# Maxima sent from SBUF straight into the query stack, and a last stage in steps of one token tile

**Profiler page.** How to read it: one execution, slowest core, us unless ns; L and a number is a source line. 1 busy time by engine, 2 the same in 40 slices (tenths; PEclk the granted TensorE clock), 3 DMA queues, 4 the chain that set the end, 5 groups by cost and what they waited for, 6 DMA issues and landing times.

```text
span 151.2 us, 3396 instructions; the slowest of 8 cores (147.9 to 151.2 us)
## 1 busy us (share of the span) xinstructions
PE 142.8 (94%) x1222; PEld 116.6 (77%) x1222; DVE 113.7 (75%) x306; ACT 110.5 (73%) x222; POOL 78.9 (52%) x100
## 2 busy tenths in 40 slices
PE   6799979999999999999999999698999999999993
PEld 4488877898998998979666855374556989998882
DVE  2579757875798689978686676743788899999983
ACT  3157638274998396657989999299999979698650
POOL 8800999524699427999980520003900359357600
PEclk9999999999999999999999999999999999999999
DMA  5995133878000000000000000000000000000002
GB/s 93 117 357 213 42 83 88 224 263 275 9 0 0 4 0 2 5 9 7 0 0 4 0 0 13 11 2 4 0 4 0 0 0 4 0 0 2 4 0 69
DMA packets 3954, 7.22 MB, mean 48 GB/s; under 512 B 609, under 2 KB 2146, under 8 KB 3810
## 3 DMA queue, kind: packets, MB, share of 16 engines
q1 hardware_dynamic: 3522, 6.75, 16.0%
q10 hardware_dynamic: 416, 0.26, 0.6%
HBM read 5.11 MB, written 0.33 MB: 36 GB/s over the span
## 4 chain that ended last, share of the span: by engine, by line
PE 71%; ACT 7%; DMA 6%; DVE 4%; POOL 4%; issue 3%; SPq 2%; DVEq 0%; ACTq 0%; POOLq 0%
PE ps L506 15%; PE ps L572 6%; PE ps L483 6%; ACT probs L749 5%; PE ps L636 5%; PE ps L522 5%; PE ps L484 4%; PE ps L487 4%; PE ps L619 4%; PE ps L563 3%; PE ps L389 2%; DMA qk_st<-squares 2%; DMA scr_m<-mpt 2%; DMA qk_st<-scr_m 2%; PE ps L494 2%
## 5 line engine op out<-in xcount | busy, mean ns | idle before, releaser
L1035 DVE TENSOR_REDUCE smax<-ps 128x2 f32<-128x1024 f32 x32 | 38.3, 1222 | 15.3 <-PE ps L522 15.3
L749 ACT ACTIVATE probs<-ps 128x1024 f32<-128x1024 f32 x32 | 30.9, 1036 | 3.3 <-PE ps L563 3.0
L506 PE MATMUL ps<-w_sb,hid 128*128 128x128 f32 x256 | 31.6, 278 | 0.0
L506 PEld LDWEIGHTS ps<-w_sb,hid 128*128 128x128 f32 x256 | 29.7, 192 | 1.1 <-issue 0.7
L709 ACT ACTIVATE hid<-ps 128x512 f32<-128x512 f32 x32 | 18.7, 604 | 10.4 <-PE ps L487 9.6
L720 ACT ACTIVATE part_y<-ps,cw 128x128 f32<-128x128 f32 x64 | 18.2, 376 | 7.1 <-PE ps L506 4.2
L483 PE MATMUL ps<-x_hi,w_hi 128*128 128x256 f32 x64 | 20.1, 315 | 0.0
L878 POOL TENSOR_TENSOR z<-z,part_y 128x256 f32<-128x256 f32 x16 | 11.7, 732 | 14.3 <-ACT part_y L720 10.3
L484 PE MATMUL ps<-x_hi,w_lo 128*128 128x256 f32 x64 | 17.9, 279 | 0.0
L487 PE MATMUL ps<-x_lo,w_hi 128*128 128x256 f32 x64 | 17.9, 279 | 0.0
L572 PE MATMUL ps<-probs,v_aug 128*32 128x256 f32 x256 | 16.7, 384 | 0.0
(11 more groups left out here) (224 smaller groups left out, 296.7 us busy)
## 6 DMA issues: line engine op xcount, KB each, us to landing
c_second<-in_second SPq DMA_DIRECT2D x1, 1028.0 KB
w_sb<-in_w SPq DMA_DIRECT2D x1, 768.0 KB, 10.2
probs<-in_w SPq DMA_DIRECT2D x1, 512.0 KB, 8.8
qk_st<-scan SPq DMA_DIRECT2D x4, 128.0 KB, 3.0
qk_st<-scan SPq DMA_DIRECT2D x8, 64.0 KB, 2.4
qk_st<-squares SPq DMA_DIRECT2D x8, 64.0 KB, 2.7
probs<-in_v SPq DMA_DIRECT2D x1, 512.0 KB, 4.6
v_sb<-in_v SPq DMA_DIRECT2D x1, 512.0 KB, 6.7
```

The source lines that it names most:

```text
L506: i = e.matmul(bank[:, at_:at_ + P], slot[:, m * HS + t * P:m * HS + (t + 1) * P], w2_sb[:, 2 * (c % E0) + m, :], start=m == 0, stop=m == 1)
L749: a(probs[:, v % PROBS].rearrange("p (u c) n -> p u (c n)", u=2), pair_of("s", v), ACT.Exp, scale=float(HD) ** -0.5).then_inc(w.p_ok, 1)
L1035: e.tensor_reduce(smax[:, t, at_:at_ + HJ + 1:HJ], pair_of("unit", n), AX.X, ALU.max).then_inc(w.max_ok, 1)
```

**Timings so far.**

| | before |
|---|---|
| time, median of 3 runs | 152.47 us (152.12 to 153.68) |
| the profiled execution's own time | 152.99 us |
| its span, slowest core | 151.2 us (cores 147.9 to 151.2) |
| granted TensorE clock | 0.999 to 1.0 on every core |
| PE busy | 142.8 us (94%) |
| DVE busy | 113.7 us (75%) |
| ACT busy | 110.5 us (73%) |
| POOL busy | 78.9 us (52%) |
| share of the chain that ended last | PE 71%, ACT 7%, DMA 6%, DVE 4%, POOL 4% |

**Task.**

```python
# layer 0
scores = norm * jnp.einsum('hbqk,hbnk->hbqn', Q, K)
attn = jax.nn.softmax(scores, axis=-1)
heads = jnp.einsum('hbqn,hbnv->hbqv', attn, V)
out = jnp.einsum('hbqv,hve->bqe', heads, W_out)
# layer 1
h = jax.nn.gelu(jnp.einsum('bsf,gf->bsg', h, W1) + b1, approximate=False)
out = jnp.einsum('bsg,dg->bsd', h, W2) + b2
return x + out
# both
x = x + s * g
```

**Modification.**

- The pieces of the maxima no longer go through a scratch tensor in DRAM (one store, a wait, two loads for each half). Four transfers a half go from `mpt` in SBUF into the query stack, one for each group of four heads, and each pair of them has a semaphore of its own, which the first and the fifth `s` step of a half wait for.
- The negative and its remainder are formed in two VectorE instructions where there were three, and the maxima lie in another order so that the four transfers find their rows side by side.
- In the last stage the turn `gT` waits for the gelu of each tile of 128 tokens, its result is copied in two instructions a half, and `mlp` waits for each of them.
- The step lists are arranged anew in places, and PSUM banks with them.

```diff
 PE_ORDER = """
-    warm.0@4 warm.1@7 warm.2@4 tick.0@7 xs.0.0@7 tick.1@4 xs.0.1@0 warm.3@3 warm.4@5 tick.2@5 lg.0@7 zT@2 u.0.0@5
-    u.0.1@3 qk.0@6 u.0.2@2 qk.1@4 u.0.3@1 u.0.4@0 u.0.5@5 y.0.0@7 y.0.1@6 unit.0@3 unit.1@0 u.0.6@5 u.0.7@2 u.0.8@7
-    unit.2@3 unit.3@5 unit.4@1 y.0.2@0 u.0.9@3 u.0.10@4 unit.5@5 unit.6@1 u.0.11@3 y.0.3@7 unit.7@2 unit.8@5 y.0.4@4
...
+    warm.0@4 warm.1@0 warm.2@4 tick.0@2 xs.0.0@7 xs.0.1@0 tick.1@1 warm.3@3 warm.4@5 tick.2@5 lg.0@5 zT@0 u.0.0@5
+    u.0.1@3 u.0.2@2 qk.0@6 qk.1@7 u.0.3@1 u.0.4@0 u.0.5@5 y.0.0@7 y.0.1@6 unit.0@3 unit.1@0 u.0.6@2 u.0.7@5 u.0.8@7
+    unit.2@3 unit.3@5 unit.4@1 y.0.2@0 u.0.9@3 u.0.10@4 unit.5@6 unit.6@1 u.0.11@3 y.0.3@7 unit.7@2 unit.8@5 y.0.4@4
...
-    pv.3 s.5@6 unit.29@1 s.6@3 y.1.7@0 s.7@1 unit.30@3 s.8@5 pv.4@7 pv.5 pv.6 unit.31@3 s.9@0 pv.7 s.10@5 s.11@2
+    pv.3 s.5@6 s.6@3 unit.29@1 y.1.7@0 s.7@1 s.8@5 unit.30@3 pv.4@7 pv.5 pv.6 unit.31@3 s.9@0 pv.7 s.10@5 s.11@2
...
 DVE_ORDER = """
-    zs0.0 zs0.1 split0.0.0 w1lo.0 z0 w1lo.1 route_a.0 split0.0.1 w1lo.2 cut.0 cut.1 route_b.0 max.0 max.1 max.2 max.3
+    zs0.0 zs0.1 split0.0.0 w1lo.0 z0 split0.0.1 w1lo.1 route_a.0 w1lo.2 cut.0 cut.1 route_b.0 max.0 max.1 max.2 max.3
...
@@ -219,7 +219,6 @@
         hid = sb("hid", [P, RING, S])
         part_y = sb("part_y", [P, 2, NT, D])
         smax = sb("smax", [P, NT, H])
-        mneg = sb("mneg", [P, NT, H])
         mp = sb("mp", [P, NT, PIECES * H], F32R)
         mpt = sb("mpt", [PIECES * H, HALVES, HS], F32R)
         probs = sb("probs", [P, PROBS, 4, HS])
@@ -270,7 +269,6 @@
         scaled_b = folded_b[:, :, :].rearrange("p a (b g) -> p (a b) g", g=G1)
         sums = sums_b[:, :].rearrange("p (a g) -> p a g", a=2)
 
-        scr_m = nc.dram_tensor("scr_m", [HALVES, PIECES * H, HS], F32).ap()
 
         ps = psum("ps", [P, BANKS, S])
 
@@ -286,8 +284,7 @@
         v1_in, v2_in = sem("v1_in"), sem("v2_in")
         stored = sem("stored")
         stacked = tuple(sem(f"stacked_{j}") for j in range(HJ))
-        m_out = (sem("m_out_0"), sem("m_out_1"))
-        shifted = (sem("shifted_0"), sem("shifted_1"))
+        shifted = tuple(tuple(sem(f"shifted_{h}_{k}") for k in range(HJ // 2)) for h in range(HALVES))
 
 
         names = (
@@ -370,11 +367,9 @@
 
             for h in range(HALVES):
                 e.wait_ge(w.mpt_ok, h + 1)
-                e.dma_start(scr_m[h], mpt[:, h, :].bitcast(F32)).then_inc(m_out[h], 16)
-                e.wait_ge(m_out[h], 16)
-                src = scr_m[h].rearrange("(p g j) n -> p g j n", p=PIECES, g=RG)
-                for p in range(PIECES):
-                    e.dma_start(q_st[SPARE + 4 * p:P:32, :, span(h)].bitcast(F32), src[p]).then_inc(shifted[h], 16)
+                for j in range(HJ):
+                    e.dma_start(q_st[SPARE:P:32 // PIECES, j, span(h)].bitcast(F32),
+                                mpt[RG * PIECES * j:RG * PIECES * (j + 1), h, :].bitcast(F32)).then_inc(shifted[h][j // 2], 16)
 
             for h in range(HALVES):
                 e.wait_ge(w.out_ok, h + 1)
@@ -445,7 +440,7 @@
                 elif kind == "hida":
                     e.wait_ge(w.ga_ok, HT * (h + 1))
                 elif kind == "gT":
-                    e.wait_ge(w.gT_ok, h + 1)
+                    e.wait_ge(w.gT_ok, HT * (h + 1))
                 elif kind == "mlpa":
                     e.wait_ge(w.out_ok, h + 1)
 
@@ -556,8 +551,8 @@
                 if kind == "s":
                     v, pair = at[0], pair_of(*step)
                     h, q, kt = v // TILES2, v % TILES2 // NT, v % NT
-                    if q == 0 and kt == 0:
-                        e.wait_ge(shifted[h], 16 * PIECES)
+                    if q < 2 and kt == 0:
+                        e.wait_ge(shifted[h][q], 16 * 2)
                     for g, j in sorted(heads(q), key=lambda head: head[1]):
                         rows_ = slice(32 * g, 32 * g + 32)
                         i = e.matmul(pair[:, g % 2, j % 2 * HS:(j % 2 + 1) * HS],
@@ -638,9 +633,9 @@
                     if kind == "hidb":
                         i.then_inc(w.g_ps, 1)
                 if kind == "gT":
-                    e.wait_ge(w.ge_ok, HT * (h + 1))
-                    for c in range(2):
-                        for t in tiles(h):
+                    for t in tiles(h):
+                        e.wait_ge(w.ge_ok, t + 1)
+                        for c in range(2):
                             at_ = c * HS + t % HT * P
                             i = e.transpose(bank[:, at_:at_ + P], ga[:, t, c * P:(c + 1) * P], ident)
                     i.then_inc(w.gT_ps, 1)
@@ -654,8 +649,8 @@
                                  start=False, stop=False)
                 if kind == "mlp":
                     bank = bank_of("mlpa", h)
-                    e.wait_ge(w.gT_ok, h + 1)
                     for t in tiles(h):
+                        e.wait_ge(w.gT_ok, t + 1)
                         for c in range(2):
                             i = e.matmul(bank[:, t % HT * P:(t % HT + 1) * P], gT[:, c, t * P:(t + 1) * P], w2m[:, c, :],
                                          start=False, stop=c == 1 and t == tiles(h)[-1])
@@ -803,7 +798,9 @@
                         a(ga[:, t, :], ga[:, t, :], ACT.Gelu).then_inc(w.ge_ok, 1)
                 if kind == "gT":
                     e.wait_ge(w.gT_ps, h + 1)
-                    e.copy(gT[:, :, span(h)], bank_of("gT", h).rearrange("p (c n) -> p c n", c=2)).then_inc(w.gT_ok, 1)
+                    for t in tiles(h):
+                        e.copy(gT[:, :, t * P:(t + 1) * P], bank_of("gT", h).rearrange(
+                            "p (c t n) -> p c t n", c=2, t=HT)[:, :, t % HT, :]).then_inc(w.gT_ok, 1)
 
         @block.gpsimd
         def _(e):
@@ -1031,17 +1028,16 @@
                     n = at[0]
                     e.wait_ge(w.s1_ps, n + 1)
                     a, t, j = n % 2, n // ROUND_UNITS * HT + n // 2 % HT, n % ROUND_UNITS // 4
-                    at_ = 2 * HJ * a + j
-                    e.tensor_reduce(smax[:, t, at_:at_ + HJ + 1:HJ], pair_of("unit", n), AX.X, ALU.max
+                    at_ = RG * j + 2 * a
+                    e.tensor_reduce(smax[:, t, at_:at_ + 2], pair_of("unit", n), AX.X, ALU.max
                                     ).then_inc(w.max_ok, 1)
                 if kind == "neg":
                     h, = at
                     e.wait_ge(w.max_ok, ROUND_UNITS * (h + 1))
-                    m2 = mp[:, tspan(h), :]
-                    link(ts(mneg[:, tspan(h), :], smax[:, tspan(h), :], -1.0, None, ALU.mult))
-                    link(e.tensor_copy(m2[:, :, 0:H], mneg[:, tspan(h), :]))
-                    tt(m2[:, :, H:2 * H], mneg[:, tspan(h), :], m2[:, :, 0:H].bitcast(F32), ALU.subtract
-                       ).then_inc(w.mp_ok, 1)
+                    m2 = mp[:, tspan(h), :].rearrange("p t (x q) -> p t q x", q=PIECES)
+                    m1 = smax[:, tspan(h), :]
+                    link(ts(m2[:, :, 0], m1, -1.0, None, ALU.mult))
+                    stt(m2[:, :, 1], m1, -1.0, m2[:, :, 0].bitcast(F32), ALU.mult, ALU.subtract).then_inc(w.mp_ok, 1)
                 if kind == "mpt":
                     h, = at
                     e.wait_ge(w.mpt_ps, h + 1)
```

More of the change, by code:

```diff
@@ L81 @@
+    unit.2@3 unit.3@5 unit.4@1 y.0.2@0 u.0.9@3 u.0.10@4 unit.5@6 unit.6@1 u.0.11@3 y.0.3@7 unit.7@2 unit.8@5 y.0.4@4
     u.0.12@3 u.0.13@2 unit.9@5 unit.10@0 u.0.14@7 y.0.5@3 u.0.15@4 unit.11@5 unit.12@0 xs.1.0@2 y.0.6@7 lg.1@3 y.0.7@4
     u.1.0@0 u.1.1@3 unit.13@5 unit.14@1 u.1.2@7 u.1.3@4 y.1.0@0 unit.15@1 unit.16@5 u.1.4@7 u.1.5@4 u.1.6@2 u.1.7@1
-    v@7 xs.1.1@3 y.1.1@4 unit.17@1 unit.18@5 y.1.2@3 mpt.0@4 lg.2@7 u.1.8@2 u.1.9@6 y.1.3@0 y.1.4@1 unit.19@3 tick.3@5
+    v@7 xs.1.1@3 y.1.1@4 unit.17@1 unit.18@5 y.1.2@3 mpt.0@0 lg.2@7 u.1.8@2 u.1.9@6 y.1.3@5 y.1.4@1 unit.19@3 tick.3@2
@@ L84 @@
     u.1.10@6 u.1.11@7 unit.20@3 unit.21@0 u.1.12@6 u.1.13@5 u.1.14@2 unit.22@6 unit.23@4 s.0@0 y.1.5@3 warm.5@2
     unit.24@6 s.1@4 s.2@1 pv.0@0 unit.25@6 unit.26@3 pv.1 u.1.15@1 rows@2 unit.27@3 s.3@6 y.1.6@5 s.4@3 unit.28@1 pv.2
-    pv.3 s.5@6 unit.29@1 s.6@3 y.1.7@0 s.7@1 unit.30@3 s.8@5 pv.4@7 pv.5 pv.6 unit.31@3 s.9@0 pv.7 s.10@5 s.11@2
+    pv.3 s.5@6 s.6@3 unit.29@1 y.1.7@0 s.7@1 s.8@5 unit.30@3 pv.4@7 pv.5 pv.6 unit.31@3 s.9@0 pv.7 s.10@5 s.11@2
     s.12@0 mpt.1@4 pv.8@7 pv.9 s.13@3 s.14@5 pv.10 pv.11 cols@1 s.15@3 pv.12@0 pv.13 pv.14 pv.15 s.16@2 s.17@4 s.18@6
-    att.0@0 s.19@4 s.20@1 s.21@6 pv.16@3 pv.17 pv.18 pv.19 s.22@4 s.23@0 yT.0@7 pv.20@3 lg1.0@5 mag.0@4 s.24@6 s.25@0
@@ L89 @@
-    pv.21 pv.22 s.26@4 s.27@6 pv.23 pv.24@2 s.28@0 s.29@3 pv.25 pv.26 pv.27 s.30@0 q.0@5 s.31@3 pv.28@7 pv.29 pv.30
-    pv.31 att.1@5 f.0.0@6 f.0.1@1 f.0.2@3 warm.6@5 tick.4@4 y2.0.0@0 yT.1@3 f.0.3@2 mag.1@1 lg1.1@3 q.1@2 y2.0.1@4
+    att.0@0 s.19@4 s.20@1 s.21@6 pv.16@3 pv.17 pv.18 pv.19 s.22@4 s.23@0 yT.0@6 pv.20@3 lg1.0@5 mag.0@4 s.24@6 s.25@0
```

(19 more changed lines are left out.)

**Outcome.** New time over old: 1.0199, so slower.

The changed kernel is slower: 155.68 us (median; three of its four runs took 155.58 to 155.69) against 152.31 us for the kernel before, a ratio of 1.0199 with a 95% interval of 1.0124 to 1.0275.

The account below looks back on a forecast made before the run. Where the change acts first, the second half's scores were taken to wait on the maxima's store, gap and load back. Sum: 152.47 - 1.4 (transfers) + 0.2 (start), about 151.3 us, range 150.0 to 152.8.

Parts of the forecast that it names:

- The direct transfers: Before the second half's scores: one hop instead of store, gap and load back removes 1.4 us of TensorE's waiting.
- The new trip: First pair of the second half's transfers: 0.58 + 0.58 + 3.13, about 4.3 us, 2.1 us sooner than before.
- The last stage and the saved VectorE step: Last stage: copying by tile brings nothing forward, 0 us; the saved VectorE step lies beside the chain, 0 us.
- The new lists at the start: Kernel start: first u step waits for a VectorE copy behind a part of estimated 1.3 us; 0.2 us counted lost.
- the strongest way to a slower kernel: Start loses the whole 1.3 us, next exponentials swallow the transfer's gain: 153.8 us; slower by over 1% given 0.10.

**Why the prediction was wrong.**

The main cause of the measured outcome is two reordered steps in the lists, neither of which belongs to the transfers or to the last stage. The filling product tick.1, moved out of the gap between TensorE's first two turns, made the kernel before 2.0% slower when it alone was moved (154.96 against 152.11 us). The copy v_hi, moved four places forward in ScalarE's list, made it 1.8% slower when it alone was moved (155.15 against 152.38 us). With v_hi and the old start of the lists put back, and everything else of the change kept, the kernel took 151.97 us, the time of the kernel before (ratio 0.9972, interval 0.9940 to 1.0005). With v_hi and this one filling product put back, and the rest of the new start kept, it took 152.10 us. The changed kernel has both moves and is 2.0% slower.

**The direct transfers.** Said: they take away 1.4 us of waiting. The mechanism was right and the size was off. The page's figure for TensorE's idle time before the second scores fell from 1.7 to 0.3 us on the slowest core, and no core waits for a transfer. But the 1.4 us was the wait of one core: over the eight traces of the kernel before, three waited at all, 1.37, 0.43 and 0.25 us. The new trip was mis-sized too, without an effect: estimated at about 4.3 us for the first pair of the second half, it took 2.4 to 3.1 us from the first issue to the last landing. The stretch that holds the wait became 0.25 us shorter in the median core. With everything but the two costly steps kept, the gain to the kernel's time was 0.4 us by the medians, and an interval that holds zero. The term of 1.4 us was read from the page of the slowest core alone, and another core sets the time as soon as that one is helped.

**The last stage and the saved VectorE step.** Said: 0 us. Both kernels take 32.6 us from the second attention output to the end of the last product, so this held.

**The new lists at the start.** Said: the first expert step waits for the logits' copy on VectorE, I count 0.2 us as lost, and 1.3 us of it is the strongest way to a slower kernel. This is the step that failed, and it failed by its mechanism. In the changed kernel's trace no core of eight waits for that copy. The VectorE part before it, estimated at 1.3 us, took 0.95 us there. With tick.1 and v_hi in their old places three cores do wait, 0.5 us each, and that kernel takes 152.10 us, no slower than before (ratio 1.0020, interval 0.9972 to 1.0069). What the reading of the new lists passed over was the step next to it. tick.1, a filling product that computes nothing that is used, looks free to move. Where it stood it kept TensorE busy between two turns that wait for VectorE. Moved, it leaves 0.40 us of extra idleness and what follows starts 0.63 us later; and on some cores the full rate comes later: at 16.3 us on the worst core of the kernel with only tick.1 moved, and until then products of 256 columns started 0.21 us apart instead of 0.12. That the move costs time is shown; that most of the cost is the late rate is read from the traces, 4 late cores of 24 against 1 of 40.

This is what the Trainium skill's page "TensorE: Matmul & The Clock Gate" says in "What's actually happening": "the default state is throttled, and activity releases the throttle". The traces agree: the products run at half rate first and at full rate only after a busy stretch, 256 columns in 0.21 us and then in 0.12. The same section calls the cost of the ramp small, under 1% of a typical kernel; here the place of one filling product, with the later rise behind it, was worth 2.0%, and the measurement decides.

**v_hi.** The prediction put this move at nothing, without a reason: it doesn't name v_hi, the copy on ScalarE that makes the high half of the second layer's weights. Its row of the kernel before shows no wait, which hides that the load it needs lands only shortly before: at 34.4 to 37.4 us on the eight cores, where v_hi started at 36.3 to 38.3 us. In the changed kernel v_hi starts when the load lands, at 34.8 to 38.7 us. Four places earlier it is ready to start 1.8 to 4.5 us too early. ScalarE has 27% of its span free and still costs time by this wait, because the steps behind v_hi hold TensorE's PSUM banks. With v_hi alone moved, TensorE stood idle for 2.34 us on the slowest core, and then its granted clock fell to 0.50 in the stretch from 42 to 44 us.

In the trace with v_hi alone moved, the next weighting on the slowest core starts at 38.55 us, 0.95 us after v_hi starts, though the products that it reads had ended by 32.83 us. The same page of the Trainium skill lists ScalarE's queue in its opening table as strictly first in, first out, and the trace agrees.

**Why two losses of about 2% make 2%, not 4%.** The time is that of the slowest core. The late rise of the rate falls hard on a few cores, and so does the fall of the clock after v_hi's wait. The kernel before has such executions as well, three of 22 at 154.72 to 155.73 us with one core at 152.9 to 153.9 us; with tick.1 alone moved none of four took less than 154.13 us. By these few runs the moves make frequent what was rare. In the changed kernel's trace the two cores with the late rise are the two that waited least for v_hi's load, 1.79 and 2.45 us, where the others waited 2.9 to 4.5 us. TensorE never stood idle behind v_hi on these two, and up to 1.6 us on the others. So the two losses did not fall on one core at their full size. This rests on one trace of the changed kernel and was not tested by itself. Left open too is which core rises late: the moment differed from 5 to 11 us between the cores of one execution of the kernel before.

**What to carry to other kernels.**

Look at every moved step of a static order, not only at those that the change is about: a step that waits for a load, moved forward in an engine's list, takes its wait with it and stops all that stands behind it. A product that only fills TensorE's time is part of the schedule where its gap is; don't let it slip out of that gap. Read a wait on every core before it goes into a sum: one of eight had 1.4 us, five had none.

**What the runs showed of the hardware that was not expected.**

- A short idle stretch of TensorE early in the kernel went with a loss several times its length: with 0.40 us more idle time between two turns, what follows started 0.63 us later, and the first unit step 1.3 us later in the median and 2.85 us later on the worst core.
- The fall of TensorE's granted clock can come in the middle of a kernel from a single wait: 0.27 us of work in 2 us, and then 0.73, 0.50 and 0.92 of the clock in the next three stretches of 2 us. It came on two of eight cores with v_hi alone moved and on one of eight in the changed kernel with its first steps back in the old order and v_hi early, behind idle times of 2.34, 2.43 and 2.32 us; on a fourth core 2.85 us of idle time passed at a granted clock of 1.00. What decides between them stays open.
- The mean granted clock of a core didn't show the half rate at the start (1.000 on both cores of the changed kernel that stayed at half rate until 16 us), while the spacing of the products, 0.21 against 0.12 us, did.
